# Gated cross-attention and quantised feed-forward: four activation buffers, three PSUM banks and another order of functions in the feed-forward

### Which function is being tuned?

```python
def bitlinear158(x, w, b):
    xq = act_quant(rms_norm(x))      # rounded to 127 steps of the row's largest value
    wq = weight_quant(w)             # -1, 0, 1 times a scale
    return jnp.einsum('bsd,od->bso', xq, wq) + b

def ffn(x, w1, b1, ln_g, ln_b, w2, b2):
    h = jax.nn.silu(bitlinear158(x, w1, b1))       # 512 -> 2048
    h = jax.nn.gelu(h, approximate=False)
    h = layer_norm(h, ln_g, ln_b)
    return bitlinear158(h, w2, b2)                 # 2048 -> 512

x = x + tanh(g_xattn[0]) * xattn(layernorm(x), ctx, pos, pos, Wq, Wkv, Wout, bout)
x = x + tanh(g_ffn[0]) * ffn(layernorm(x), w1, b1, ln_g, ln_b, w2, b2)
```

### What was edited?

Four activation buffers (the two of before, and the first two of the weight staging buffers); z takes the memory of the attention's probabilities and then of each earlier tile's activation. The hidden products go round three PSUM banks. Three of tile 0's four hidden products and the turning of tile 2's row stand inside the last attention tile. The mean is made by ScalarE right after Gelu. The two last ternary passes move from the last attention tile to the end of the one before. ScalarE's order becomes Silu 0, Gelu 0, variance 0, Silu 1 and 2, Gelu 1, variance 1, Gelu 2, variance 2, squares 0, Silu 3, Gelu 3 and the rest; VectorE's and GpSimd's orders follow. The transposes of the quantised hidden rows wait for all 16 Silus.

```diff
--- before.py
+++ after.py
@@ -165,9 +165,9 @@
         HI, LO = (slice(0, 3, 2), slice(0, 2)), (1, 2)
         probs = [pv_mem[:, n, :] for n in range(2)]
         oT = [pv_mem[:, 2 + n, :] for n in range(2)]
-        hid = [m[:, :, :].rearrange("p c n -> p (c n)") for m in (rope_mem, halves_mem)]
+        hid = [m[:, :, :].rearrange("p c n -> p (c n)") for m in (rope_mem, halves_mem)] + [m[:, :] for m in stage[0:2]]
         zqT = zqT_mem[:, :].bitcast(BF16).rearrange("p (c n) -> p c n", n=P)
-        z = stage[0:2]
+        z = [pv_mem[:, :, :].rearrange("p c n -> p (c n)")] + hid[0:3]
 
         abs_junk = [w2T[:, n * KF // NW:(n + 1) * KF // NW, :].rearrange("p c n -> p (c n)") for n in range(NW)]
         junk = xn_mem[:, :, :].rearrange("p c n -> p (c n)").bitcast(BF16)
@@ -175,7 +175,8 @@
 
         bank = [keep.enter_context(nc.psum_tensor(f"bank{n}", [P, 512], F32)) for n in range(8)]
         bS, bO, bR = bank[0:2], bank[2:4], bank[4:8]
-        bQ = [bR[0], bR[0], bR[1], bO[0]]
+        bQ = [bR[0], bR[0], bR[1], bR[1]]
+        bH = [bR[0], bR[3], bR[2]]
         q_bank, k_bank = ([pair[t == 1] for t in range(NT)] for pair in ((bR[1], bO[0]), (bR[2], bO[1])))
         NB = 2 + NT
         big_rows, big_all = bS[0], bS[1]
@@ -439,7 +440,7 @@
                     elif t == 2:
                         pe.wait_ge(s_max, NCH * NT)
                     else:
-                        pe.wait_ge(s_x1, NT)
+                        pe.wait_ge(s_xqT, 3)
                     src = integers(x1n, 0, D)
                     for j in range(KD):
                         pe.transpose(bQ[t][:, :].bitcast(F16)[:, P * j:P * j + P], src[:, P * j:P * j + P],
@@ -459,8 +460,10 @@
                             pe.wait_ge(s_scale, 2)
                         if n == 1:
                             pe.wait_ge(s_mT, NT)
-                        at_least(pe, s_silu, NF * t + n - 1)
-                        dst = bR[0] if n % 2 == 0 else bR[3]
+                        if n == 2:
+                            pe.wait_ge(s_max, NCH * NT)
+                        at_least(pe, s_silu, NF * t + n - 2)
+                        dst = bH[(NF * t + n) % 3]
                         pe.matmul(dst[:, :], r3T[32 * n:32 * n + 3, t % 2, :], b1s[32 * n:32 * n + 3, :], start=True,
                                   stop=False)
                         for kc in range(KD):
@@ -472,13 +475,13 @@
                 def hidden_rows(t, half):
 
                     pe.wait_ge(s_zq[half], t + 1)
-                    pe.wait_ge(s_max, NCH * NT)
-                    pe.wait_ge(s_r3T, 3)
+                    pe.wait_ge(s_silu, NF * NT)
+                    pe.wait_ge(s_r3T, NT)
                     at_least(pe, s_zqT[half], t)
                     for j in range(8):
                         m = 8 * half + j
                         ins = pe.transpose(bR[1 + half][:, :].bitcast(F16)[:, P * j:P * j + P],
-                                           integers(z[t % 2], P * m, P), identh[:, :])
+                                           integers(z[t], P * m, P), identh[:, :])
                     ins.then_inc(s_zqTp, 1)
 
                 def ffn_out(t, half):
@@ -514,6 +517,7 @@
                     some(queries_next, 3 if k > 5 else 0)
                 maxima_transposed(0)
                 some(queries_next, 99)
+                hidden_first = hidden(0)
                 for b in range(NT):
                     r, n = b + 1, b + 2
                     on_r, on_n = r < NT, n < NT
@@ -533,6 +537,10 @@
                             rows_transposed(n)
                         if on_r and k >= 3:
                             score_chunk(r, k - 3)
+                        if b == NT - 1 and k in (1, 2, 3):
+                            some(hidden_first, 1)
+                        if b == NT - 1 and k == 5:
+                            quantised_row(2)
                     if on_r:
                         score_chunk(r, 6)
                         score_chunk(r, 7)
@@ -542,7 +550,7 @@
                     outp = out_projection(b)
                     some(qk, 12)
                     if b == NT - 1:
-                        some(hidden(0), NF)
+                        some(hidden_first, 99)
                     some(outp, 1)
                     if on_r:
                         maxima_transposed(r)
@@ -551,18 +559,15 @@
                     if b in (1, 2):
                         quantised_row(b - 1)
 
-                quantised_row(2)
                 some(hidden(1), NF)
+                hidden_third = hidden(2)
+                some(hidden_third, 2)
                 quantised_row(3)
-                some(hidden(2), NF)
+                some(hidden_third, 99)
                 some(hidden(3), NF)
-                hidden_rows(0, 0)
-                hidden_rows(0, 1)
                 for t in range(NT):
-                    if t != 1:
-                        later = 1 if t == 0 else t
-                        hidden_rows(later, 0)
-                        hidden_rows(later, 1)
+                    hidden_rows(t, 0)
+                    hidden_rows(t, 1)
                     ffn_out(t, 0)
                     ffn_out(t, 1)
 
@@ -639,32 +644,43 @@
 
                 def silu(t, n):
                     act.wait_ge(s_h, t * NF + n + 1)
-                    if n == 0:
-                        at_least(act, s_z1, t - 1)
+                    if n == 0 and t < 2:
                         act.wait_ge(s_qlo, 2 * NT)
                         act.wait_ge(s_stk, STK * NT)
-                    act.activation(hid[t % 2][:, 512 * n:512 * n + 512], (bR[0] if n % 2 == 0 else bR[3])[:, :],
+                    if n == 0 and t >= 2:
+                        act.wait_ge(s_tern, NW + t - 1)
+                    act.activation(hid[t][:, 512 * n:512 * n + 512], bH[(NF * t + n) % 3][:, :],
                                    ACT.Silu, scale=lane(f1["dq"], t)).then_inc(s_silu, 1)
 
                 def gelu(t):
                     act.wait_ge(s_silu, NF * (t + 1))
-                    act.activation(hid[t % 2], hid[t % 2], ACT.Gelu,
+                    act.activation(hid[t], hid[t], ACT.Gelu,
                                    accum_out=lane(f2["sum"], t)).then_inc(s_gelu, 1)
+                    act.wait_ge(s_gelu, t + 1)
+                    act.activation(lane(f2["neg_mu"], t), lane(f2["sum"], t), ACT.Copy,
+                                   scale=-1.0 / F).then_inc(s_mu3, 1)
+
+                def junk_free():
+
+                    act.wait_ge(s_xTp, NT)
+                    at_least(act, s_var3, junk_uses["variance"])
+                    at_least(act, s_ssq, junk_uses["squares"])
 
                 def variance(t):
                     act.wait_ge(s_mu3, t + 1)
-                    act.wait_ge(s_xTp, NT)
-                    at_least(act, s_var3, t)
-                    at_least(act, s_ssq, 2 * (t if t > 1 else 0))
-                    act.activation(junk, hid[t % 2], ACT.Square, bias=lane(f2["neg_mu"], t),
+                    junk_free()
+                    act.activation(junk, hid[t], ACT.Square, bias=lane(f2["neg_mu"], t),
                                    accum_out=lane(f2["var"], t)).then_inc(s_var3, 1)
-
-                def squares(t, half):
-                    act.wait_ge(s_z, 2 * t + half + 1)
-                    act.wait_ge(s_var3, max(t + 1, 2))
-                    at_least(act, s_ssq, 2 * t)
-                    act.activation(junk[:, HF * half:HF * half + HF], z[t % 2][:, HF * half:HF * half + HF], ACT.Square,
-                                   accum_out=ssq2[:, t, half:half + 1]).then_inc(s_ssq, 1)
+                    junk_uses["variance"] += 1
+
+                def squares(t):
+                    for half in range(2):
+                        act.wait_ge(s_z, 2 * t + half + 1)
+                        if half == 0:
+                            junk_free()
+                        act.activation(junk[:, HF * half:HF * half + HF], z[t][:, HF * half:HF * half + HF],
+                                       ACT.Square, accum_out=ssq2[:, t, half:half + 1]).then_inc(s_ssq, 1)
+                    junk_uses["squares"] += 2
 
                 def integers_out(t):
                     act.wait_ge(s_zqTp, 2 * t + 1)
@@ -704,10 +720,7 @@
                     for n in range(NF):
                         silu(t, n)
 
-                def squares_row(t):
-                    squares(t, 0)
-                    squares(t, 1)
-
+                junk_uses = {"variance": 0, "squares": 0}
                 for b in range(NT - 1):
                     on_n = b + 2 < NT
                     exponential(b, 0)
@@ -732,6 +745,9 @@
                         ternary(NW * b // 2)
                         ternary(NW * b // 2 + 1)
                     attention_high(b)
+                    if b == 2:
+                        ternary(NW + 2)
+                        ternary(NW + 3)
                     if on_n:
                         high_half(b + 2, 0)
                         high_half(b + 2, 1)
```

(80 more changed lines are left out.)

### Where does the old version spend its time?

One profiled execution on the slowest core, in us unless ns is written; L12 is line 12 of the kernel. 1 busy time (PEld: TensorE's weight loads), 2 busy tenths in 40 slices (PEclk: granted clock), 3 DMA queues, 4 the chain that ended last, 5 costly groups with the idle time before them and its releaser, 6 DMA issues.

```text
span 249.7 us, 3338 instructions; the slowest of 8 cores (245.1 to 249.7 us)
## 1 busy us (share of the span) xinstructions
PE 177.6 (71%) x1227; PEld 111.9 (45%) x1227; DVE 139.9 (56%) x270; ACT 127.2 (51%) x154; POOL 97.8 (39%) x121
## 2 busy tenths in 40 slices
PE   0176368918999998798794968797943969484764
PEld 0154255607758766475573646453511223331431
DVE  3697956661444633686539633321338973469761
ACT  2370467237444489204763624844179583957510
POOL 2263759329560670006929202600125716022330
PEclk9997755895756997569799558659985595799599
DMA  5979991000006306200000000630000000002011
GB/s 120 298 242 312 175 316 58 0 0 0 3 1 199 140 3 235 101 0 0 3 3 1 0 3 0 192 147 0 0 0 1 0 3 0 0 0 83 1 43 45
DMA packets 3928, 17.02 MB, mean 68 GB/s; under 512 B 828, under 2 KB 828, under 8 KB 2248
## 3 DMA queue, kind: packets, MB, share of 16 engines
q1 hardware_dynamic: 3912, 16.81, 21.7%
HBM read 15.76 MB, written 1.05 MB: 67 GB/s over the span
## 4 chain that ended last, share of the span: by engine, by line
PE 53%; DVE 20%; ACT 11%; issue 8%; POOL 5%; DMA 2%; POOLq 1%; SPq 0%; ACTq 0%; DVEq 0%
PE bank L286 12%; PE bank L467 7%; PE bank L397 5%; PE bank L360 5%; PE bank L347 4%; PE bank L381 3%; PE bank L464 3%; PE bank L406 3%; PE bank L492 3%; PE bank L383 3%; DVE neg_max L995 2%; POOL rope_mem L802 2%; DMA rows<-in_x 2%; DVE stage L1095 2%; ACT pv_mem L626 2%
## 5 line engine op out<-in xcount | busy, mean ns | idle before, releaser
L626 ACT ACTIVATE pv_mem<-bank,e_scale 128x512 f32<-128x512 f32 x32 | 21.8, 688 | 26.0 <-PE bank L383 26.0
L995 DVE TENSOR_REDUCE neg_max<-bank 128x4 f32<-128x512 f32 x32 | 21.3, 687 | 12.4 <-PE bank L360 11.8
L802 POOL TENSOR_TENSOR rope_mem<-rope_mem 128x512 f32<-128x512 f32 x8 | 10.2, 1280 | 39.0 <-DVE rope_mem L983 38.9
L360 PE MATMUL bank<-KT,QT 64*128 64x128 f16 x128 | 15.8, 285 | 10.6 <-DVE neg_max L995 8.4
L383 PE MATMUL bank<-mT,sel 64*128 64x128 bf16 x128 | 21.9, 250 | 0.0
L381 PE MATMUL bank<-QT,KT 64*128 64x128 f16 x128 | 21.8, 249 | 0.0
L467 PE MATMUL bank<-w1T,xqT 128*128 128x512 bf16 x64 | 21.1, 464 | 0.0
L347 PE MATMUL bank<-identh,halves_mem 128*128 128x128 f16 x128 | 11.8, 265 | 10.5 <-ACT halves_mem L604 6.1
L397 PE MATMUL bank<-pv_mem,v_sb 128*32 128x128 f32 x256 | 17.3, 353 | 2.8 <-ACT pv_mem L626 2.6
L786 POOL TENSOR_SCALAR stage<-stage,sw 128x2048 f32<-128x2048 f32 x8 | 15.6, 1970 | 7.8 <-DVE sw L960 7.8
L492 PE MATMUL bank<-w2T,zqT_mem 128*128 128x512 bf16 x64 | 16.3, 411 | 3.2 <-ACT zqT_mem L672 2.1
(11 more groups left out here) (196 smaller groups left out, 431.4 us busy)
## 6 DMA issues: line engine op xcount, KB each, us to landing
stage<-in_w1T SPq DMA_DIRECT2D x4, 1024.0 KB, 25.7
stage<-in_w2T SPq DMA_DIRECT2D x4, 1024.0 KB, 5.6
rows<-in_x SPq DMA_DIRECT2D x4, 256.0 KB, 12.4
rope_mem<-in_Wq SPq DMA_DIRECT2D x1, 1024.0 KB, 7.7
halves_mem<-in_Wkv SPq DMA_DIRECT2D x1, 1024.0 KB, 12.3
pv_mem<-in_Wout SPq DMA_DIRECT2D x1, 1024.0 KB, 18.3
stage<-in_ln_g SPq DMA_DIRECT2D x1, 1024.0 KB, 4.7
stage<-in_ln_b SPq DMA_DIRECT2D x1, 1024.0 KB, 5.8
```

The source lines that it names most:

```text
L360: ins = pe.matmul(bR[1 + k % 2][:, P * p:P * p + P], QT[t % 2][row:row + 64, pair, :], KT[t % 2][row:row + 64, pair, :], start=True, stop= ...
L626: act.activation(probs[k % 2], bS[k % 2][:, :], ACT.Exp, scale=e_scale[:, t:t + 1]).then_inc(s_exp, 1)
L995: dve.tensor_reduce(neg_max[:, 4 * k:4 * k + 4], bR[1 + k % 2][:, :].rearrange("p (a n) -> p a n", n=P), AX_X, ALU.max, negate=True).then_ ...
```

### How fast was the old version?

| | before |
|---|---|
| time, median of 3 | 250.3 us (249.53 to 251.05) |
| the profiled execution | 251.62 us, span of its slowest core 249.7 us |
| spans of the 8 cores | 245.1 to 249.7 us |
| busy share PE, DVE, ACT, POOL | 71%, 56%, 51%, 39% |
| mean granted TensorE clock | 0.766 to 0.780 of full speed |
| chain that ended last, share | PE 53%, DVE 20%, ACT 11%, issue 8%, POOL 5% |

### Did it help?

New time over old: 1.0033, so close to no change.

The changed kernel takes 251.78 us (median of 20 runs, 250.13 to 252.67), the kernel before 250.84 us over as many runs: a ratio of 1.0033, 95% interval 1.0017 to 1.0049. It is 0.3% slower, and the interval lies above 1, where six microseconds of gain were forecast.

The account below looks back on a forecast made before the run. No engine is full; a chain from TensorE's products through ScalarE's passes to VectorE's bounds the feed-forward. 249.7 - 6 - 0.5 gives near 243, about 244.0 us as a time, 8 times in 10 between 240.5 and 249.0.

Parts of the forecast that it names:

- the last Silu thereby 6 us earlier: Feed-forward, ScalarE: counting its passes in order, the last Silu, ending at 212.54 before, should end near 206.5, minus 6 us.
- the forecast's sum: Whole kernel: 249.7 - 6 - 0.5, near 243, and about 244 us as a time.
- Attention ends 2 us earlier: Before the output projection: only tile 0's fourth product remains, transposes start near 171 instead of 172.79, gaining about 2 us.
- an attention tile 2.5 us longer: Last attention tile: takes in tile 0's three first products, loses two ternary passes, and grows by about 2.5 us.
- The stall of 7.54 us: TensorE, before tile 3's row is turned: its wait for GpSimd's integers, 7.54 us, goes as the mean leaves GpSimd.
- The stage behind takes 36.5 us: Behind the last Silu: about 36.5 us instead of 37.2, VectorE's holes taking in most of its added passes.
- The strongest way to the other side: Attention tile: low clock delays exponentials, ScalarE's queue holds later transposes; costing 4 us, about 252.5 us; chance of slower 0.08.

### Why was the prediction wrong?

The prediction said 244.0 us, 240.5 to 249.0, by three steps: tile 3's attention ends 2 us earlier, the last Silu thereby 6 us earlier, and the stage behind it takes 36.5 us instead of 37.2. Measured were 251.78 us against 250.84.

**The main cause.** The forecast gain of the middle stage, from tile 3's attention to the last Silu, is real, 4.1 us. It was spent in the stages before and behind it, which grew by 2.0 and 3.1 us, and in both by the place of one step in VectorE's in-order queue. The first is tile 2's row integers, put ahead of the normalisation of tile 3's attention: VectorE stood still for 11.71 us, for the last 4 of them with tile 3's attention lying ready (from 165.4), and with it the output projection and ScalarE. Moving that one step behind the attention brought the time from a ratio of 1.0033 to 0.9964, and letting the projection's transposes pass tile 0's fourth hidden product as well to 0.9913. The second is tile 2's factors, which stood behind tile 3's normed passes and tile 1's result: moving them ahead of both brought 0.9880. With both repairs the kernel took 245.38 us, ratio 0.9812 (0.9764 to 0.9860). That lies in the predicted range, but it does not bear out the forecast's sum, as the projection ahead of the fourth hidden product is an order that the forecast did not have.

**Attention ends 2 us earlier: wrong, in the sign.** The stage up to tile 3's sum grew from 25.7 to 27.7 us. The step reckoned TensorE's and ScalarE's orders and took VectorE's as it was. But `row_integers_out(2)` writes one of two buffers in turn, so it waits for all four hidden products of tile 0, and the change put it ahead of `normalise`. The fourth product in turn waits for the first Silu, which stands in ScalarE's queue behind the last passes of the attention and a table load of 1.28 us. The diff showed the move, and the body of the function the wait. In numbers: 2 us of gain with an attention tile 2.5 us longer asked for some 4.5 us less from where TensorE brings the attention back to one row per token to the start of the projection. It was 0.5 us less, 9.89 us (163.95 to 173.84) instead of 10.38 (164.52 to 174.90). With the step moved back it was 7.75 us (163.90 to 171.65), so the step alone cost 2.1 us of it.

Behind the wait came a second cost that the step did not have. The three parts of the projection took 4.39 us instead of 3.04, at a granted clock of 0.60 (172 to 178 us), after TensorE had stood for 1.35 and 1.87 us in a stretch that four hidden products had filled before (a wait of 1.50 us follows in both kernels). That is 1.35 us of the 2.0. With the row integers moved back the clock stayed up on five cores, whose stage took 23.9 to 24.2 us, and not on three, with 26.5.

What the step said of the attention tile itself was too pessimistic: from the first scores to the same point it took 12.0 us before (152.51 to 164.52) and 13.1 after (150.87 to 163.95), 1.1 us more instead of 2.5. The granted clock was 1.00 there after the change and 0.50 from 160 to 164.5 us in the kernel before; no run separates that from the moved products and ternary passes.

**The stall of 7.54 us goes and this stage gets shorter: right.** That wait fell to 0.43 us, and the stage from tile 3's sum to the last Silu from 33.8 to 29.7 us, 4.1 us, where the forecast had 6 less 2. The two further table loads cost 1.28 us each, as taken. The last Silu itself came only 2.1 us earlier, counted from tile 2's sum, and not 6, because the attention ahead of it had lost 2.0.

**The stage behind takes 36.5 us: wrong by 3.7 us.** It took 40.2. (36.5 instead of 37.2 is 0.7 us; the forecast's sum used 0.5, which changes nothing here.) The step counted passes and holes of VectorE and let free engines run ahead. It did not follow which tile's factors stand behind which other step. The old order had two tiles' second products behind it by 227.5 us, 15 us after the last Silu; the new one at the same distance has one. Tiles 1, 2 and 3 go through factors, integers, transposes and products one after the other, and tile 2's factors, whose input was ready at 224.59, started at 230.66: tile 3's normed passes, put ahead of them by the change, ran until 229.83, and tile 1's result waited for tile 1's products until 229.96. With tile 2's factors moved ahead of both, this stage took 36.1 us. That more room for VectorE alone does not help was seen where tile 1's normed passes were moved ahead of tile 0's factors: 1.0028, no change.

**The clock of TensorE: not in the sum.** The forecast had no term for it behind the last Silu. There the second products of a tile had taken 3.6 to 5.0 us before. After 10.85 us of idle TensorE its granted clock was 0.50 in the next 6 us, the lower of its levels (1.2 of 2.4 GHz), and the second products of three tiles took 5.2 to 5.3 us each, the last tile's 3.63. Windows of the changed kernel (window, its length, busy time of PE, PEld, DVE, ACT and POOL, granted clock, DMA):

```profile
194.60:205.00 10.40, 0.00 (x0) 0.00 (x0) 5.11 (x4) 10.16 (x14) 1.24 (x5) 0.63 0.00 0
205.00:211.00 6.00, 4.52 (x22) 2.39 (x23) 5.89 (x9) 3.29 (x6) 4.53 (x4) 0.50 0.00 0
```

Filling the waits with 76 unused products made the kernel 2.1 us shorter, 0.9 us of it in this stage; two tiles' second products stayed slow even so (4.36 and 5.31 us), so the clock's whole price is open. The Trainium skill, "TensorE: Matmul & The Clock Gate", section "HAM oscillation — how this bites in real kernels", tells of the same: gaps in TensorE's work lower its clock, and the work behind them starts cold. The trace agrees, with 0.50 after the gap; with the gap filled by products the clock was 1.00 (195 to 205 us).

**The strongest way to the other side** was a low clock in the attention tile together with ScalarE's queue, for 252.5 us. The time came close to it, by luck, as it came another way: the clock in the attention tile was full (1.00 from 152 to 163.5 us) and fell only behind it, in the projection, and the transposes that now wait for all Silus were not on the path (VectorE took up their result at 211.68, after passes of its own, and was busy until 221.65).

Left open: why TensorE's clock falls on some cores of one kernel and not on others, in the projection (3.0 or 5.4 us with the row integers moved back) and in the hidden products (the stage to the last Silu took 29.7 us or 32 to 33.6 us with the projection's transposes moved ahead as well). It takes part of the first repair's gain: 5.4 us in its stage, 3.0 us in the time.

### What carries over to other kernels?

Before a reordering is priced, walk the in-order queue of every engine, the ones that the change seems not to be about too, and ask of each moved step what its waits are, those for a free buffer above all: one step ahead of its time holds all that stands behind it. In a pipeline of tiles, put the short step that starts a tile's last leg (here the factors, 0.9 us up to the multiplier) ahead of long passes for a later tile and ahead of a result that itself still waits. Count what a wait does to TensorE's clock as well: here the work behind the waits cost 1.35 us more in the projection. Bringing more work forward on an engine with holes helps only if its holes are what the end waits for.

### What did the runs show of the hardware?

A tiny GpSimd operation waits out a VectorE pass that reads two operands of SBUF: the power of one column took 0.55 us alone and 2.46 us beside the centring pass (128x2048, 2.35 us), and a multiplication by -1 took 2.24 us instead of 0.19 beside another (timeline of POOL in the changed kernel):

```profile
180.05 2.24 POOL L831 TENSOR_SCALAR f_neg_mu<-mv 128x1 f32<-128x1 f32 x1 [21.09 <-DVE mv L1046]
```

The Trainium skill, "GPSIMD Engine Reference", section "8. Key points", says that GpSimd shares its SBUF interfaces with VectorE and contends with its instructions of two SBUF inputs. The trace agrees, with these two times. A switch of ScalarE's table between Silu and Gelu cost 1.28 us, and the pass behind it started at once (the Silu ends at 191.09, the load runs from 191.11 to 192.39, the Gelu starts at 192.40).
